# Context means taken from the linear context stage and made by ScalarE inside the retention stage

## The chip, the core and the metric

One core of a Trainium2 chip runs the whole program as one launch. The metric is the device time of that launch in microseconds (us); lower is better. TensorE is written PE in the profile (its weight loads PEld), VectorE DVE, ScalarE ACT, GpSimd POOL and SyncE, whose queue issues the DMAs, SP.

## The reference

The program is a decoder of four layers with twelve blocks over 16 sequences of 100 tokens with 256 features, all in float32. Two blocks matter here. They follow each other at the head of the program:

```python
# block 1, retention with 8 heads (q, k rotated; values and gate 1024 wide)
x = x + L0_attn_ref(_layernorm(x), Wq, Wk, Wv, Wg, Wo, gn_weight, gn_bias)
# block 2: a linear layer over [layernorm(x), mean of the context over its 361 rows]
x = x + L0_xattn_ref(_layernorm(x), ctx_1024, W, b)   # ctx_1024 is (16, 361, 256)
```

Block 2 joins the normalised rows of a sequence (100 x 256) with the mean of that sequence's context (256 numbers, the same for all 100 rows), multiplies by a 512 x 256 weight and adds a bias. Neither the contexts nor their means depend on x. The other ten blocks are not touched.

## The kernel before

The kernel works through the blocks as stages. `close_stage` puts a drain on TensorE, ScalarE, VectorE and GpSimd, each of which raises `stage_end`; `open_stage` makes all five queues wait for it. So a stage starts when the last of the four engines is through, and the loads that belong to a stage are issued only then. Each engine runs its own instructions strictly in the order in which they are written; semaphores tie the queues together. PSUM has four single banks, handed out in turn by `Turns.claim`, which waits until the bank's last user has emptied it.

**Retention** (`retention`, the first stage) takes one sequence per step and is skewed over `for n in range(B + 4)` on every engine. In step n TensorE makes scores and the values and gate of sequence n (`split_pairs`, L394), the output projection of sequence n-4 (L394 with L_Wo), the transposes of sequence n-3 (L495) and the eight head outputs of sequence n-1 (L505). ScalarE's step is: four evictions of values and gate (L531, L536), `split_hi` for the next sequence (L514), its part in the layer norm that the next block needs (`k.nxt.scalar(n - 4)`: two rows normalised in steps 8, 12 and 16 and, for the last group, 19, at L259; a transposed group copied out in steps 9, 13 and 17 at L332), and the copy of the first half of the transposes (`oT`, L547). VectorE and GpSimd do the group norm and the gating (L617 to L636, L659, L663) and VectorE adds the projection to x (L599). Steps 16 to 19 have no new sequence.

**The linear context stage** (`context_linear`) loads a weight `L_xattn_WT` (512 KB) and a bias row, then 16 contexts `ctxT` (361 KB each) in a ring of four tiles. VectorE sums each context over its 361 columns (L710), scales all 32 columns of sums by 1/361 (L712) and repeats each mean 100 times into `context_mean_spread` (L714). TensorE transposes the last group of normalised rows, waits for the weight and for the spread, and then does eight matmul instructions per sequence; VectorE adds the bias (L717) and the result (L720) and measures the rows for the next norm (L222, L224).

The wait that stands ahead of all matmuls of that stage:

```python
            pe.wait_ge(*w_loaded.at(1))
            pe.wait_ge(*spread_done.at(1))
            for b in range(B):
```

Of the kernel before, what the change touches and what calls it, by code (L numbers as in the profile page):

```python
# [91 lines left out]
class Core:  # L92
    def __init__(self, nc, A, stack):
# [11 lines left out]
        self.minus_half = sb("minus_half", [P, 2 * GB])  # L105
        pairs = [stack.enter_context(nc.psum_tensor(f"scores{i}", [P, 2, BANK], F32)) for i in range(2)]
# [34 lines left out]
class Stage:  # L141
# [15 lines left out]
    def sb(self, name, shape, dt=F32):  # L157
        self.core.n += 1
        return self.stack.enter_context(self.core.nc.sbuf_tensor(f"{name}_{self.core.n}", shape, dt))
# [243 lines left out]
def retention(k):  # L403
    nc = k.nc
    pe, act, dve, pool = nc.tensor, nc.scalar, nc.vector, nc.gpsimd
    with k.stage() as s:
# [21 lines left out]
        wo_loaded = s.loaded()  # L428
        hi_done, lo_done = s.flag("part_hi_done"), s.flag("part_lo_done")
# [5 lines left out]
        def sync():  # L435
            for (tile, n, c), sig in zip(whole, whole_loaded):
                nc.sync.dma_start(tile[:], k.A["L0_" + n][c * P:(c + 1) * P, :]).then_inc(sig.tick(), 16)
            nc.sync.dma_start(wo[:], k.A["L0_Wo"].rearrange("(c p) n -> p c n", p=P)).then_inc(wo_loaded.tick(), 16)

# [70 lines left out]
        def scalar():  # L510
# [4 lines left out]

            for i, (tile, n, c) in enumerate(whole):
                act.wait_ge(*whole_loaded[i].at(1))
                act.activation(vg[i // 2][0][:, c, :], tile[:], ACT.Copy).then_inc(hi_done.tick(), 1)
            k.cur.scalar_rest()
            split_hi(0)  # L520
            for n in range(B + 4):
# [18 lines left out]
                if n >= 4:  # L540
                    k.nxt.scalar(n - 4)
                if 3 <= n < B + 3:
                    b = n - 3
                    act.wait_ge(*one.full(("oT", b, 0)))
                    if b >= 2:
                        act.wait_ge(*one.full(("out", b - 2)))
                    act.activation(oT[b % 2][:, 0:4, :],  # L547
                                   one.tile(("oT", b, 0))[:, 0:GC].rearrange("p (c t) -> p c t", t=T),
                                   ACT.Copy).then_inc(one.free(("oT", b, 0)), 1)
# [119 lines left out]
def context_linear(k):  # L669
    nc = k.nc  # L670
    pe, act, dve, pool = nc.tensor, nc.scalar, nc.vector, nc.gpsimd
    with k.stage() as s:
        w, w_loaded = s.weight("L0_xattn_WT")
        bias, bias_loaded = s.row("L0_xattn_b")
        mean = s.sb("context_mean", [P, DC * B])
        spread = s.sb("context_mean_spread", [P, DC * B, T])
        ctx = s.ring("contextT", 4, [P, DC, S2])
        ctx_loaded = [s.loaded() for _ in ctx]
        summed, spread_done = s.flag("context_summed"), s.flag("mean_spread")
        one = Turns(k.singles)  # L680

        def sync():
            for b in range(B):
                if b >= 4:
                    nc.sync.wait_ge(*summed.at(b - 3))
                nc.sync.dma_start(ctx[b % 4][:], k.A["ctxT"][b]).then_inc(ctx_loaded[b % 4].tick(), 16)

        def tensor():
            k.cur.tensor_rest(one)
            pe.wait_ge(*w_loaded.at(1))  # L690
            pe.wait_ge(*spread_done.at(1))
            for b in range(B):
                bank = one.claim(pe, ("out", b))
                if b == GB * (NG - 1):
                    for c in range(DC):
                        pe.wait_ge(*k.cur.xnT_done(c))
# [9 lines left out]
        def vector():  # L706
            k.cur.vector_rest()
            for b in range(B):
                dve.wait_ge(*ctx_loaded[b % 4].at(b // 4 + 1))
                dve.tensor_reduce(mean[:, b * DC:(b + 1) * DC], ctx[b % 4][:], AX.X, ALU.add).then_inc(summed.tick(), 1)  # L710
            dve.wait_ge(*summed.at(B))
            dve.tensor_scalar(mean[:], mean[:], 1.0 / S2, None, ALU.mult).then_inc(k.dve_step.tick(), 1)  # L712
            dve.wait_ge(*k.dve_step.now())
            dve.tensor_copy(spread[:], mean[:].unsqueeze(2).broadcast_to([P, DC * B, T])).then_inc(spread_done.tick(), 1)  # L714
# [14 lines left out]
        sync(), tensor(), scalar(), vector(), gpsimd()  # L729
# [2708 lines left out]
```

## Time and profile before

| | us |
|---|---|
| median of 3 runs | 3839.18 (3837.24 to 3849.84) |
| the profiled execution, own time | 3845.21 |
| its span, first to last instruction | 3843.9 |
| retention, to the issue of the next stage's first load | 377.57 |
| linear context stage, to the issue of the next stage's first load | 377.57 to 444.71 |

Rows of the timeline read: start, length, engine, line, operation, output<-input, shapes, count, and in brackets how long the engine had been idle and what ended that. Rows of the chain of waits read: start, length, what the chain stood on. "issue" there is time for which the profile names no releaser.

### The profile page before, as it was taken

The page shows a single profiled execution, that of the slowest core. Times are in us where ns is not written, and L with a number is a line of the kernel's source. Part 1 is how long each engine was busy: PE and PEld are TensorE (multiplying, and loading weights), DVE is VectorE, ACT ScalarE, POOL GpSimd, SP SyncE. Part 2 cuts the span into 40 slices and gives each one's busy share as a digit, 9 for nine tenths or more (in the row PEclk, how much of TensorE's full clock was granted, in tenths as well). Part 3 has the DMA queues.
Part 4 walks back from the last instruction along what each step waited for, and adds up shares of the span by engine and source line. Part 5 has one row for each costly group of instructions (what it writes and reads, how often), then busy time and mean ns, then how long its engine had stood idle before and what let it go on. Part 6 is the DMA issues. An engine that isn't in the chain of part 4 may idle for free.

```text
span 3843.9 us, 67992 instructions
## 1 busy us (share of the span) xinstructions
PE 3045.4 (79%) x27044; PEld 2411.9 (63%) x27044; DVE 2050.5 (53%) x4881; ACT 1338.2 (35%) x3077; POOL 646.4 (17%) x512
## 2 busy tenths in 40 slices
PE   6997574888999997588788876825863869999996
PEld 3665474556888885355566664624862548788884
DVE  4566502555666666622567664552434655555554
ACT  1111032224444454311344443203431225555552
POOL 2333102001232222000000000031003003223231
PEclk9999687988999998788888887957985989999998
DMA  3000482001000000100100000023311010000000
GB/s 86 1 1 17 154 283 74 8 5 65 14 10 14 10 10 24 39 0 0 30 17 17 13 11 6 2 79 97 113 42 41 2 57 13 9 12 10 9 5 26
DMA packets 94151, 136.95 MB, mean 36 GB/s; under 512 B 14898, under 2 KB 72186, under 8 KB 93712
## 3 DMA queue, kind: packets, MB, share of 16 engines
q1 hardware_dynamic: 87696, 124.65, 10.3%
q0 software_dynamic: 6144, 7.96, 0.7%
q8 instruction: 219, 3.59, 0.4%
q14 instruction: 92, 0.75, 0.1%
HBM read 116.44 MB, written 18.02 MB: 35 GB/s over the span
## 4 chain that ended last, share of the span: by engine, by line
PE 61%; issue 14%; DVE 12%; ACT 5%; POOL 4%; DMA 3%; POOLq 1%; SPq 1%; ACTq 0%; DVEq 0%
PE bank L394 41%; PE bank L1622 4%; PE scores L1596 3%; PE scores L1219 3%; PE bank L1608 2%; PE bank L2017 2%; DVE neg_max L1272 1%; PE scores L1208 1%; PE bank L1248 1%; POOL L_expert_in L911 1%; DVE o L628 1%; PE scores L1985 1%; POOL gathered L927 1%; PE bank L1231 1%; POOL o L663 1%
## 5 line engine op out<-in xcount | busy, mean ns | idle before, releaser
L1870 POOL TENSOR_TENSOR probs<-probs,softmax_small 100x722 f32<-100x722 f32 x256 | 353.2, 1401 | 886.2 <-DVE softmax_small L1806 886.2
L394 PE MATMUL bank<-Wv_hi,context_hi_lo 128*128 128x512 f32 (+3 forms) x960 | 322.1, 383 | 44.8 <-DVE context_hi_lo L1742 35.5
L394 PE MATMUL bank<-context_hi_lo,Wk_hi 128*128 128x362 f32 x1152 | 316.4, 356 | 3.7 <-DVE probsT L2166 3.7
L252 POOL TENSOR_TENSOR rstd<-rstd,minus_half 100x4 f32<-100x4 f32 x56 | 57.8, 1033 | 1354.6 <-DVE rstd L234 1354.3
L394 PEld LDWEIGHTS bank<-context_hi_lo,Wk_hi 128*128 128x128 f32 x1152 | 200.4, 189 | 44.3 <-DVE probsT L2166 4.7
L394 PEld LDWEIGHTS bank<-Wv_hi,context_hi_lo 128*128 128x128 f32 (+1 forms) x960 | 174.5, 186 | 82.4 <-issue 51.5
L322 PE MATMUL bank<-ident,xn 100*128 100x100 f32 x384 | 58.8, 314 | 182.2 <-ACT xn L259 117.4
L1608 PE MATMUL bank<-ident,probs 100*128 100x100 f32 (+1 forms) x1536 | 173.0, 257 | 23.1 <-DVE kT L1765 12.6
L394 PE MATMUL bank<-context_hi_lo,Wk_lo 128*128 128x362 f32 x576 | 189.0, 328 | 0.0
L1608 PEld LDWEIGHTS bank<-ident,probs 100*128 100x128 f32 (+1 forms) x1536 | 158.3, 152 | 47.4 <-DVE kT L1765 16.0
L1711 ACT ACTIVATE probs<-probs,softmax_small 100x361 f32<-100x361 f32 x256 | 150.0, 589 | 101.6 <-DVE softmax_small L1795 101.6
L394 PE MATMUL bank<-Wv_lo,context_hi_lo 128*128 128x512 f32 (+3 forms) x480 | 181.2, 377 | 0.0
L1711 ACT ACTIVATE probs<-scores,softmax_small 100x361 f32<-100x361 f32 x256 | 141.3, 560 | 98.4 <-DVE softmax_small L1800 98.4
L1622 PE MATMUL bank<-probsT,values 128*64 128x100 f32 (+1 forms) x3072 | 161.6, 253 | 14.3 <-DVE probsT L1813 12.4
L322 PEld LDWEIGHTS bank<-ident,xn 100*128 100x128 f32 x384 | 48.1, 181 | 195.5 <-ACT xn L259 123.8
L1622 PEld LDWEIGHTS bank<-probsT,values 128*64 128x64 f32 (+1 forms) x3072 | 137.3, 137 | 47.4 <-issue 24.2
L1261 ACT ACTIVATE probsT<-scores 100x800 f32<-100x800 f32 (+2 forms) x90 | 79.3, 882 | 246.9 <-PE scores L1219 246.9
L259 ACT ACTIVATE xn<-x,rstd 100x256 f32<-100x256 f32 x96 | 52.4, 593 | 317.9 <-DVE rstd L241 317.9
L1272 DVE TENSOR_REDUCE neg_max<-scores 100x8 f32<-100x800 f32 (+2 forms) x90 | 94.3, 1048 | 122.0 <-PE scores L1219 121.5
L1596 PE MATMUL scores<-kT,qT 64*100 64x362 f32 x1536 | 158.6, 338 | 0.0
L2083 ACT ACTIVATE probs<-scores,neg_max 100x361 f32<-100x361 f32 x256 | 123.6, 564 | 96.7 <-DVE neg_max L2158 96.7
L1720 ACT ACTIVATE probsT<-bank 105x200 f32<-105x200 f32 x256 | 84.4, 338 | 205.9 <-PE bank L1608 205.7
(391 smaller groups left out, 7217.2 us busy)
## 6 DMA issues: line engine op xcount, KB each, us to landing
w<-in_L_ffn_W SPq DMA_DIRECT2D x32, 1024.0 KB, 10.3
contextT<-in_ctxT SPq DMA_DIRECT2D x64, 361.0 KB, 3.0
w<-in_L_ffn_moe_w SPq DMA_DIRECT2D x16, 1024.0 KB, 9.3
L_expert_in<-zero SPq DMA_DIRECT2D x8, 500.0 KB
expert_in<-L_expert_in SPq DMA_DIRECT2D x8, 500.0 KB
L_expert_out<-expert_out SPq DMA_DIRECT2D x8, 500.0 KB
L_xattn_Wq<-in_L_xattn_Wq SPq DMA_DIRECT2D x2, 1024.0 KB
L_xattn_Wo<-in_L_xattn_Wo SPq DMA_DIRECT2D x2, 1024.0 KB
```

The costliest lines, as they stand in the source:

```text
L322: ins = pe.transpose(bank.t[:, j * T:(j + 1) * T], k.xn[0:T, g * GB + j, c * P:(c + 1) * P], k.ident[0:T, 0:T])
L394: ins = pe.matmul(out, lhsT, rhs, start=(i == 0), stop=(i == len(pairs) - 1))
L1219: last[turned] = pe.matmul(self.scores_of(slot.t, n)[:, j, e * n:(e + 1) * n], fixed, moving, start=self.mask is None, stop=self.mask is N ...
L1261: act.activation(self.pT[step % 3][0:n, :, 0:n].rearrange("p (j e) t -> p j e t", e=2), self.scores_of(self.two.tile(("scoresT", step)), n ...
L1272: dve.tensor_reduce(self.top[step % 2][0:n, self.HD:2 * P - self.HD].rearrange("p (e x) -> p x e", e=2) [:, 0::self.STRIP, :], self.scores ...
L1596: ins = pe.matmul(slot.t[0:T, i, 0:S2 + 1], q[turn % QRING][rows, x, cols], kT[n % KRING][rows, y, :], start=(step == 0), stop=(step == 2))
L1608: ins = pe.transpose(bank.t[0:kn, (2 * j + i) * T:(2 * j + i + 1) * T], probs[n % 4][0:T, i, k0:k0 + kn], k.ident[0:T, 0:T])
L1622: ins = pe.matmul(bank.t[i * HD:(i + 1) * HD, 0:T], v[b % 2][0:kn, kc, (2 * u + i) * HD:(2 * u + i + 1) * HD], pT[n % 2][0:kn, kc, i, :], ...
L1711: ins = act.activation(p[0:T, i, :], source[:, i, :], ACT.Exp, bias=sm[0:T, 1, i:i + 1], scale=-1.0 if masked else 1.0, accum_out=sm[0:T, ...
L1720: act.activation(pT[n % 2][0:kn, KC - 1], one.tile(key)[0:kn, 0:2 * T].rearrange("p (i t) -> p i t", t=T), ACT.Copy).then_inc(one.free(key ...
L1870: pool.tensor_tensor(p, p, inv.unsqueeze(2).broadcast_to([T, 2, S2]), ALU.mult).then_inc(normalised.tick(), 1)
L2083: ins = act.activation(probs[n % 4][0:T, i, :], S[0:T, i, 0:S2], ACT.Exp, bias=top[n % 4][0:T, i:i + 1], scale=1.0)
```

## The change

The means move to the retention stage. The SP queue of that stage loads the 16 contexts behind its weights, two tiles deep; ScalarE, in each of steps 4 to 19, behind the norm's part and ahead of the `oT` copy, copies the two halves of one context (128 x 361) with scale 1/361 into a scratch tile, the sum going to `context_mean` through the accumulator output. The second copy waits for the first. `context_mean` is now kept for the whole program. The linear context stage loads no context and sums nothing: VectorE spreads the means in four parts, one per group of four sequences, and TensorE waits for a group's part ahead of that group.

```diff
--- before.py
+++ after.py
@@ -103,6 +103,7 @@
         self.mv = sb("mv", [P, B, 2])
         self.rstd = sb("rstd", [P, 3, B])
         self.minus_half = sb("minus_half", [P, 2 * GB])
+        self.context_mean, self.context_summed = sb("context_mean", [P, DC * B]), self.flag("context_summed")
         pairs = [stack.enter_context(nc.psum_tensor(f"scores{i}", [P, 2, BANK], F32)) for i in range(2)]
         singles = [stack.enter_context(nc.psum_tensor(f"bank{i}", [P, BANK], F32)) for i in range(4)]
         self.pairs = [Bank(t, sem(f"scores{i}_full"), sem(f"scores{i}_free")) for i, t in enumerate(pairs)]
@@ -426,6 +427,8 @@
         whole_loaded = [s.loaded() for _ in whole]
         wo = s.sb("L0_Wo", [P, VC, D])
         wo_loaded = s.loaded()
+        ctx, ctx_copy = s.ring("contextT", 2, [P, DC, S2]), s.sb("context_copy", [P, S2])
+        ctx_loaded = [s.flag(f"mean_context_loaded{i}", 16) for i in range(2)]
         hi_done, lo_done = s.flag("part_hi_done"), s.flag("part_lo_done")
         rotated, parts_done = s.flag("rotated"), s.flag("rotary_parts_done")
         gn_eps, gn_rstd = s.flag("gn_var_eps"), s.flag("gn_rstd_done")
@@ -436,6 +439,10 @@
             for (tile, n, c), sig in zip(whole, whole_loaded):
                 nc.sync.dma_start(tile[:], k.A["L0_" + n][c * P:(c + 1) * P, :]).then_inc(sig.tick(), 16)
             nc.sync.dma_start(wo[:], k.A["L0_Wo"].rearrange("(c p) n -> p c n", p=P)).then_inc(wo_loaded.tick(), 16)
+            for b in range(B):
+                if b >= 2:
+                    nc.sync.wait_ge(*k.context_summed.at(DC * (b - 1)))
+                nc.sync.dma_start(ctx[b % 2][:], k.A["ctxT"][b]).then_inc(ctx_loaded[b % 2].tick(), 16)
 
         def tensor():
             def rotary(g):
@@ -513,6 +520,15 @@
                     act.wait_ge(*one.full(("g", b - 2, 1)))
                 act.activation(xp[b % 2][:, 0], k.xnT[:, :, b * T:(b + 1) * T], ACT.Copy).then_inc(hi_done.tick(), 1)
 
+            def context_mean(b):
+                act.wait_ge(*ctx_loaded[b % 2].at(b // 2 + 1))
+                for c in range(DC):
+                    if b or c:
+                        act.wait_ge(*k.context_summed.now())
+                    act.activation(ctx_copy[:], ctx[b % 2][:, c, :], ACT.Copy, scale=1.0 / S2,
+                                   accum_out=k.context_mean[:, b * DC + c:b * DC + c + 1]
+                                   ).then_inc(k.context_summed.tick(), 1)
+
             for i, (tile, n, c) in enumerate(whole):
                 act.wait_ge(*whole_loaded[i].at(1))
                 act.activation(vg[i // 2][0][:, c, :], tile[:], ACT.Copy).then_inc(hi_done.tick(), 1)
@@ -539,6 +555,7 @@
                         split_hi(b + 1)
                 if n >= 4:
                     k.nxt.scalar(n - 4)
+                    context_mean(n - 4)
                 if 3 <= n < B + 3:
                     b = n - 3
                     act.wait_ge(*one.full(("oT", b, 0)))
@@ -672,25 +689,16 @@
     with k.stage() as s:
         w, w_loaded = s.weight("L0_xattn_WT")
         bias, bias_loaded = s.row("L0_xattn_b")
-        mean = s.sb("context_mean", [P, DC * B])
-        spread = s.sb("context_mean_spread", [P, DC * B, T])
-        ctx = s.ring("contextT", 4, [P, DC, S2])
-        ctx_loaded = [s.loaded() for _ in ctx]
-        summed, spread_done = s.flag("context_summed"), s.flag("mean_spread")
+        spread, spread_done = s.sb("context_mean_spread", [P, DC * B, T]), s.flag("mean_spread")
         one = Turns(k.singles)
-
-        def sync():
-            for b in range(B):
-                if b >= 4:
-                    nc.sync.wait_ge(*summed.at(b - 3))
-                nc.sync.dma_start(ctx[b % 4][:], k.A["ctxT"][b]).then_inc(ctx_loaded[b % 4].tick(), 16)
 
         def tensor():
             k.cur.tensor_rest(one)
             pe.wait_ge(*w_loaded.at(1))
-            pe.wait_ge(*spread_done.at(1))
             for b in range(B):
                 bank = one.claim(pe, ("out", b))
+                if b % GB == 0:
+                    pe.wait_ge(*spread_done.at(b // GB + 1))
                 if b == GB * (NG - 1):
                     for c in range(DC):
                         pe.wait_ge(*k.cur.xnT_done(c))
@@ -705,13 +713,10 @@
 
         def vector():
             k.cur.vector_rest()
-            for b in range(B):
-                dve.wait_ge(*ctx_loaded[b % 4].at(b // 4 + 1))
-                dve.tensor_reduce(mean[:, b * DC:(b + 1) * DC], ctx[b % 4][:], AX.X, ALU.add).then_inc(summed.tick(), 1)
-            dve.wait_ge(*summed.at(B))
-            dve.tensor_scalar(mean[:], mean[:], 1.0 / S2, None, ALU.mult).then_inc(k.dve_step.tick(), 1)
-            dve.wait_ge(*k.dve_step.now())
-            dve.tensor_copy(spread[:], mean[:].unsqueeze(2).broadcast_to([P, DC * B, T])).then_inc(spread_done.tick(), 1)
+            for g in range(NG):
+                part = slice(g * GB * DC, (g + 1) * GB * DC)
+                dve.tensor_copy(spread[:, part, :], k.context_mean[:, part].unsqueeze(2).broadcast_to([P, GB * DC, T])
+                                ).then_inc(spread_done.tick(), 1)
             dve.wait_ge(*bias_loaded.at(1))
             for b in range(B):
                 dve.tensor_tensor(k.x[0:T, b, :], k.x[0:T, b, :], bias[0:T, :], ALU.add).then_inc(k.dve_step.tick(), 1)
@@ -726,7 +731,7 @@
             for b in range(B):
                 k.nxt.gpsimd(b)
 
-        sync(), tensor(), scalar(), vector(), gpsimd()
+        tensor(), scalar(), vector(), gpsimd()
 
 
 class Router:
```

## Rows read from the trace of the kernel before

**Rows 1.** The page's first part: busy time of each engine.

```profile
PE 3045.4 (79%) x27044; PEld 2411.9 (63%) x27044; DVE 2050.5 (53%) x4881; ACT 1338.2 (35%) x3077; POOL 646.4 (17%) x512
```

**Rows 2.** The chain of waits where the two stages meet.

```profile
376.42 0.60 ACT xn L259
377.01 0.53 ACTq L129
...
377.57 3.64 DMA L_xattn_WT<-in_L_xattn_WT
381.20 24.70 issue
```

**Rows 3.** Timeline of the linear context stage, all engines.

```profile
379.30 0.57 DVE L341 COPY xnT<-bank 128x400 f32<-128x400 f32 x1 [2.27 <-PE bank L322]
...
403.98 1.83 DVE L714 COPY context_mean_spread<-context_mean 128x3200 f32<-128x3200 f32 x1
...
405.90 2.00 PE L394 MATMUL bank<-L_xattn_WT,xnT 128*100 128x256 f32 x4 [26.71 <-issue]
...
409.71 0.42 DVE L720 TENSOR_TENSOR x<-x,bank 100x256 f32<-100x256 f32 x1 [3.58 <-PE bank L394]
...
410.78 1.03 PE L394 MATMUL bank<-L_xattn_WT,context_mean_spread 128*100 128x256 f32 x4
```

**Rows 4.** Costliest groups between 377.5 and 444.5 us; busy us, mean ns, idle before.

```profile
L710 DVE TENSOR_REDUCE context_mean<-contextT 128x2 f32<-128x722 f32 x16 | 14.4, 905 | 9.5 <-DMA contextT<-in_ctxT 9.4
```

**Rows 5.** Windows: length, busy time and count per engine, clock, DMA share, GB/s.

```profile
0.00:37.50 37.50, 6.39 (x33) 5.20 (x33) 19.01 (x57) 11.59 (x18) 4.27 (x8) 1.00 0.77 218
...
377.50:405.90 28.40, 1.59 (x8) 1.32 (x9) 17.06 (x20) 0.51 (x2) 0.00 (x0) 0.50 0.72 230
405.90:417.00 11.10, 11.10 (x41) 8.26 (x42) 5.78 (x18) 0.00 (x0) 0.18 (x1) 0.80 0.00 0
```

**Rows 6.** Timeline of ScalarE in a common step of retention.

```profile
189.41 0.50 ACT L547 ACTIVATE oT<-bank 128x400 f32<-128x400 f32 x1 [2.94 <-PE bank L495]
193.93 0.60 ACT L531 ACTIVATE v<-bank 100x512 f32<-100x512 f32 x1 [4.02 <-PE bank L394]
```

**Rows 7.** Timeline of retention around step 8, whose norm part is long.

```profile
218.92 0.60 ACT L531 ACTIVATE v<-bank 100x512 f32<-100x512 f32 x1
...
220.11 0.40 PE L394 MATMUL bank<-Wv_hi,xnT_hi_lo 128*100 128x512 f32 x1
...
229.37 0.81 PE L495 MATMUL bank<-ident,o 100*128 100x100 f32 x4 [1.84 <-DVE x L599]
```

**Rows 8.** Timeline of the last steps of retention.

```profile
352.43 5.34 PE L394 MATMUL bank<-L_Wo,oT 128*100 128x256 f32 x16 [7.31 <-ACT oT L547]
...
358.84 0.50 ACT L547 ACTIVATE oT<-bank 128x400 f32<-128x400 f32 x1 [0.18 <-PE bank L495]
...
361.12 0.41 DVE L599 TENSOR_TENSOR x<-x,bank 100x256 f32<-100x256 f32 x1
...
363.30 5.03 PE L394 MATMUL bank<-L_Wo,oT 128*100 128x256 f32 x16 [1.15 <-DVE oT L608]
```

**Rows 9.** ScalarE elsewhere: with accumulator, plain copy, table load.

```profile
904.00 0.60 ACT L1711 ACTIVATE probs<-probs,softmax_small 100x361 f32<-100x361 f32 x1 [2.55 <-DVE softmax_small L1795]
904.50 0.19 ACT L1711 ACTIVATION_READ_ACCUMULATOR probs<-probs,softmax_small 100x1 f32 x1
...
L1685 ACT ACTIVATE kT<-bank 128x362 fp32r<-128x362 f32 x128 | 60.9, 476 | 38.9 <-PE bank L394 38.2
...
L536 ACT ACT_TABLE_LOAD x1 | 1.3, 1283 | 0.0
```

**Rows 10.** The chain of waits at the start of a later stage.

```profile
2939.61 5.60 DMA L_Wqk<-in_L_Wqk
```

**Rows 11.** L_Wo, the last load of retention: issue, and time to landing.

```profile
L438 SPq DMA_DIRECT2D L_Wo<-in_L_Wo x1: 434/434/434, 15.7 to 15.7; - x1
...
DMA to landing us min/median/max: 18.8/18.8/18.8
```

## The prediction, made before the changed kernel ran

> **What bounds the kernel now.** I read the busy times first. TensorE works 79% of the span and ScalarE a third of it [rows 1], so TensorE sets most of the time, ScalarE has room on average, and a stretch in which TensorE idles is worth its full length. The chain of waits shows such a stretch. The linear context stage opens at 377.57 us with the issue of its weight, which lands 3.64 us later, at 381.20; then comes 24.70 us for which the chain names no work ("issue") [rows 2]. The timeline says what it is: TensorE's first matmul starts at 405.90 after 26.71 us idle, and the only thing that ends just ahead of it is VectorE's spread of the means, 403.98 + 1.83 = 405.81 [rows 3]. Before the spread stand 16 sums of 905 ns, 14.4 us of work, with 9.4 us of waiting for contexts between them [rows 4], and over the whole stretch the DMA engines run at 230 GB/s while TensorE is busy for 1.59 of 28.4 us at a granted clock of 0.50 [rows 5]. So the end of this wait is set by loads and sums that do not depend on x. Once it runs, the stage is paced by TensorE: VectorE's add waits for it (3.58 us for the first, cold result) [rows 3].
>
> **What goes.** The 16 context loads, 16 sums, the scaling of the sums and the single spread leave the stage's head. What is late next is the weight: TensorE waits for it first, and it is there at 381.20. VectorE ends its part of the last transposes at 379.30 + 0.54 = 379.84 (the row's 0.57 less some overlap) [rows 3]. The first of four spreads is a quarter of a 1.83 us copy, 0.46 plus a fixed part, I take 0.5: ready at 380.4, 0.8 us ahead of the weight. All four end at about 381.9, the bias add of sequence 0 at 382.3, and the first result cannot be there before 381.25 + 3.8 = 385.1 by the row of 409.71 against 405.90. So the spread and the bias add cost nothing; without that cover they would cost 0.5 to 1. First matmul at 381.25 in place of 405.90: **-24.65**.
>
> The weight's landing has one other near row, 5.60 us for a weight of the same 512 KB at the start of a later stage [rows 10]. I take 3.64, the row of this very load, behind which only the bias now queues instead of the bias and four contexts. The other end is kept: 0 to +2.0.
>
> **The clock.** TensorE runs at 0.50 of its clock (1.2 GHz) during the wait and climbs back only during its work: 0.80 on average over 405.9 to 417 [rows 5]. Its first three groups of four matmuls take 410.78 - 405.90 = 4.88 us. A warm group takes 1.03 with overlap, about 0.87 from start to start, so three would take 2.6: the cold start costs 2.3. After the change the gap ahead of it is 2 us behind the transposes, not 26.7, but the transposes run at 0.50 too. I take -0.5 between 0 and -2.3.
>
> **What ScalarE takes on.** Per step two copies of 128 x 361 with the sum read out. No row has that form. A plain copy of 362 columns is 476 ns [rows 9]. With accumulator (an Exp with a bias tile) it is 0.60, and its read-out starts 0.50 after it and takes 0.19, so 0.69 for one [rows 9]. The first gives 0.48 - 0.10 + 0.19 = 0.57 for one and, as the second waits for the first, about 1.2 for the pair; the second gives 1.38 and a little for the wait, 1.45. Copy is the nearer row: 1.2 per step, 19.2 us in all, against 14.4 for VectorE's sums. Where does it lie?
>
> Common steps: ScalarE stands idle 2.94 us ahead of its copy of oT and 4.02 us ahead of its next value copy [rows 6]. 1.2 fits into the first. Cost 0; without cover it would be 1.2 a step.
>
> Steps 8 and 12, where two normalised rows come first: ScalarE is late already, its value copy at 218.92 follows with no idle time [rows 7]. Now oT's copy ends near 220.1 instead of 218.9. Its PSUM bank is the one that TensorE claims for the second half of the values, started at 220.11 [rows 7]. By the order of claims that start slips by up to 0.4. But TensorE idles 1.84 us at 229.37 for VectorE's add to x [rows 7], and that chain (group norm, GpSimd, VectorE) takes nothing from ScalarE in between. Absorbed: 0, bound 0.8 for both steps.
>
> Step 16: TensorE waits 7.31 us for just this copy, until 352.43 [rows 8]. The projection moves 1.2 later, so do the transposes behind it. What they wait for next is VectorE's add at 361.12 [rows 8], which VectorE reaches late by its own work; the projection then ends at 359.0, 2.1 us ahead of it. In step 17 the copies at 358.84 [rows 8] move by 2.4 to end at about 361.8, still ahead of 363.30, the start of the next projection, which VectorE's half of oT releases. Absorbed: 0, bound +1.2. There is a chance of a gain: that projection takes 5.03 us for 16 matmuls, cold in part, where 16 at the warm pace above (0.87 for four) take 3.5, and TensorE now has a shorter gap ahead of it. Bound -1.5; taken as 0.
>
> Step 19: nothing covers it. The last norm rows of ScalarE start at 376.42, its drain follows and opens the next stage at 377.57 [rows 2]. The last pair goes between the two: **+1.2**, bound 1.45. The ring does not hold it up: context 15 is issued once pair 13 is done, near 361, more than 14 us ahead, and even a larger load lands in 5.60 [rows 10].
>
> The SP queue: 16 issues behind L_Wo. The last 14 wait for a pair, and behind them on that queue is only the next stage, which waits for all engines anyway. The first two, 722 KB, come behind L_Wo, which is issued at 15.7 and lands 18.8 us later, long before its first use in step 4 [rows 11]. If they took bandwidth from the loads ahead, at 218 GB/s [rows 5] that is 3.4 us at most. I take 0: the loads that the first steps need are issued well ahead of both.
>
> **Sum:** -24.65 - 0.5 + 1.2 = -24.0. In the profiled execution 3845.21 - 24.0 = 3821.2, of which the span is 1.3 less. That execution lies 6.0 above the median of the runs, so the median goes from 3839.18 to 3815.2.
>
> **The rivals.** (a) *The means land on TensorE's path in every step.* ScalarE becomes what retention waits for. For it: step 16 waits for ScalarE's copy. Against: the idle times in a common step [rows 6]. Price 16 x 1.2 = 19.2, left -5.5: 3833.7. The Trainium skill, ScalarE: Activation LUTs, section "Rules for kernel authors", speaks for this side: it sends adds and multiplies to VectorE and away from ScalarE. By it this is 19.2 us of ScalarE's time for 14.4 of VectorE's; the trace agrees that the engine is the slower one here, but says that its time is free.
>
> (b) *A table switch, the slower side.* If the copy with accumulator wanted another table than Silu, each step would load two, 1.28 each [rows 9]: 3.8 a step. That is above the 2.94 of idle; with all of it on the path, 61 - 24.65 = +36: 3875. It decides for slower from (24.65 + 11.5) / 16 = 2.3 us per step. Against it: copies, Silu and the normalisation alternate in retention with a single load at L536 [rows 9].
>
> (c) *The weight comes late*, 5.60 in place of 3.64 [rows 10]: -22.0, 3817.2.
>
> (d) *A quarter of the spread is not a quarter of its time.* At 1.83 each VectorE is busy to 387.2, 2.1 past the first result, and the start slips 0.4: about -21, 3818.
>
> (e) *The change does not bring the start forward*, because something other than the spread holds TensorE, as the chain names no releaser. Then only the +1.2 is left: 3840.4. Against: 405.81 and 405.90.
>
> **How the numbers follow.** Chances: forecast 0.80, (c) 0.08, (d) 0.04, (a) 0.04, (e) 0.02, (b) 0.02. A measurement of this kernel tells about 0.3%, 11.5 us, from no change. Faster by more than that: the forecast, (c) and (d), 0.92. Within: (a) and (e), 0.06. Slower: (b), 0.02. Low end: the lowest run 3837.24 - 24.65 + 1.2 - 2.3 - 1.5 = 3810.0. High end: the profiled execution 3845.21 - 24.65 + 1.45 + 2.0 + 1.2 = 3825.2. The range 3810 to 3825 holds the forecast, (c) and (d), so it stands for the likeliest case too.
>
> **What the profile after would show.** The first matmul of the linear stage about 3.7 us behind the issue of L_xattn_WT, released by the weight. Four spreads of about 0.5 us, no sums. Pairs of copies with two read-outs, 1.2 us, in steps 4 to 19 with no table load. The common step of retention no longer than before, and a wait of ScalarE ahead of oT shorter by the pair. The start of the linear stage 1.2 us later than 377.57. Wrong it would be if retention's steps grew, if the weight or the spread were late, or if a clock level changed over a later stretch that the change does not touch.

## The result, and the profile after

The changed kernel took 3819.02 us (median of 6 runs, 3808.53 to 3825.95), the kernel before 3838.89 (6 runs, 3833.81 to 3849.84) in the same comparison. The ratio is 0.9939 with a 95% interval of 0.9920 to 0.9958. A second series of 6 runs of the changed kernel gave 0.9932 (0.9915 to 0.9949). That is 23 to 26 us of 3839; the forecast was 24.0. The median alone fell by 19.9. Single executions of either kernel lie up to 17 us apart, so the ratios are worth more than the medians, and the profiles more than either: in them the stage can be measured by itself.

The page and the chain of waits of the changed kernel, where the two stages meet (start, length, what the chain stood on):

```profile
PE 3052.4 (80%) x27044; PEld 2415.8 (63%) x27044; DVE 2034.9 (53%) x4867; ACT 1358.6 (36%) x3141; POOL 646.1 (17%) x512
```

```profile
377.91 0.59 ACT xn L260
378.50 0.49 ACT context_copy L528 x2
379.02 0.51 ACT context_copy L528
...
379.70 1.61 PE bank L323 x8
...
383.44 10.93 PE bank L395 x40
```

The 24.70 us of "issue" of [rows 2] are gone. In their place the chain runs from ScalarE's last norm row over its last pair of copies and its drain into the transposes. ScalarE's busy share rose by one point, TensorE's too.

The timeline of the same place:

```profile
379.67 0.38 SPq L177 DMA_DIRECT2D L_xattn_WT<-in_L_xattn_WT  x1
...
381.89 2.02 DVE L718 COPY context_mean_spread<-context_mean 128x800 f32<-128x800 f32 x4
...
383.42 1.26 PEld L395 LDWEIGHTS bank<-L_xattn_WT,xnT 128*100 128x100 f32 x4 [2.43 <-DMA L_xattn_WT<-in_L_xattn_WT]
383.42 2.03 PE L395 MATMUL bank<-L_xattn_WT,xnT 128*100 128x256 f32 x4 [2.13 <-DVE context_mean_spread L718]
```

The weight is issued at 379.67, 2.10 later than before [rows 2]. The first matmul starts at 383.42, 22.48 sooner than at 405.90 [rows 3]. From the opening of the stage to its first matmul it is 3.75 in place of 28.33. The matmul's row names the spread as its releaser, but the four spreads are 2.02 us long in all and the first, the only one that this matmul needs, ended at about 382.46 (one by itself takes 0.57, see below). The weight, 3.64 behind its issue in [rows 2], would be there at 383.31, and TensorE's weight load of the same moment names it. The three further profiles of this kernel name the weight in both rows; one is shown below.

The stretches of the stage, as in [rows 5], in the changed kernel:

```profile
378.00:384.00 6.00, 2.17 (x10) 1.73 (x11) 2.61 (x7) 2.09 (x7) 0.00 (x0) 0.50 0.32 107
384.00:390.00 6.00, 6.00 (x21) 4.37 (x20) 2.27 (x7) 0.00 (x0) 0.00 (x0) 0.70 0.00 0
390.00:421.00 31.00, 26.08 (x133) 19.49 (x131) 24.02 (x76) 4.86 (x10) 4.28 (x4) 1.00 0.00 1
```

The clock is at 0.50 up to the first matmuls and climbs during them. Over the 6 us from the first matmul on it averages 0.65, against 0.62 in the kernel before: it starts as cold as before, though the gap ahead is only 2 us and not 27.

The new work in a common step of retention (ScalarE alone), to be read beside [rows 6]:

```profile
199.56 0.50 ACT L528 ACTIVATE context_copy<-contextT 128x361 f32<-128x361 f32 x1
199.96 0.19 ACT L528 ACTIVATION_READ_ACCUMULATOR context_copy<-contextT 128x1 f32 x1
200.18 0.51 ACT L528 ACTIVATE context_copy<-contextT 128x361 f32<-128x361 f32 x1
200.59 0.19 ACT L528 ACTIVATION_READ_ACCUMULATOR context_copy<-contextT 128x1 f32 x1
202.61 0.51 ACT L564 ACTIVATE oT<-bank 128x400 f32<-128x400 f32 x1 [1.82 <-PE bank L502]
207.15 0.60 ACT L547 ACTIVATE v<-bank 100x512 f32<-100x512 f32 x1 [4.04 <-PE bank L395]
```

The pair takes 1.22 us from 199.56 to 200.78. The wait ahead of oT's copy shrank from 2.94 to 1.82, the wait ahead of the value copy is 4.04 as before, and so is the step.

### The profile page after: what moved, and what is told of

It is laid out like the page before. It is cut to its first block, busy times and chain, and to the rows that moved or that the text cites. A ratio compares the mean times of both kernels' runs of the same rounds, so it can differ in the third digit from the quotient of the medians.

```text
span 3824.7 us, 68060 instructions
## 1 busy us (share of the span) xinstructions
PE 3052.4 (80%) x27044; PEld 2415.8 (63%) x27044; DVE 2034.9 (53%) x4867; ACT 1358.6 (36%) x3141; POOL 646.1 (17%) x512
## 3 DMA queue, kind: packets, MB, share of 16 engines
q8 instruction: 219, 3.59, 0.4%
## 4 chain that ended last, share of the span: by engine, by line
PE 59%; issue 15%; DVE 12%; ACT 5%; POOL 5%; DMA 3%; POOLq 1%; SPq 1%; ACTq 0%; DVEq 0%
PE bank L395 40%; PE bank L1627 4%; PE scores L1601 3%; PE scores L1224 3%; PE bank L1613 2%; PE bank L2022 2%; PE scores L1213 1%; DVE neg_max L1277 1%; PE bank L1253 1%; DVE o L645 1%; POOL L_expert_in L916 1%; PE scores L1990 1%; POOL o L680 1%; POOL gathered L932 1%; POOL gn_small L676 1%
## 5 line engine op out<-in xcount | busy, mean ns | idle before, releaser
L1627 PE MATMUL bank<-probsT,values 128*64 128x100 f32 (+1 forms) x3072 | 161.0, 253 | 14.4 <-DVE probsT L1818 12.5
```

Of the source, the lines that this page charges most:

```text
L1627: ins = pe.matmul(bank.t[i * HD:(i + 1) * HD, 0:T], v[b % 2][0:kn, kc, (2 * u + i) * HD:(2 * u + i + 1) * HD], pT[n % 2][0:kn, kc, i, :], ...
```

## The experiments

Each ratio is to the kernel before, measured on the same chip, with its 95% interval. Line numbers (L) are those of each kernel; "..." in a diff marks lines left out. "Head outputs" are the 16 matmuls onto `scores` in each step of retention. In steps 9 and 13 TensorE waits for VectorE's add to x ahead of the last transposes before them. "Opening" is the issue of the linear stage's weight, or, where that load was moved, the start of the transposes 0.03 us behind it.

**The changed kernel again.** No edit. The opening stood 2.1 us late in the first profile and the pair explains about half of it.

> The changed kernel once more, unaltered. What is asked: retention opened the next stage 2.1 us later than before (379.67 against 377.57), of which the last pair of copies explains 1.3. Theory A (clock): the rest is where TensorE's granted clock happened to fall, above all the eight head outputs of step 13, which took 3.33 us instead of 1.91 at a clock of 0.56. Then this profile has that group at another length or place, the stages behind the linear one differ by a few us up or down from the last profile, and the linear stage itself stays at 42.4 us from its weight's issue to the next stage's first issue. Theory B (the pairs cost): the 3.33 is there again in step 13 and the issue of the linear stage's weight stands at 379.7 within 0.3. Time: a ratio to before of 0.994 within 0.002, as the first six runs gave.

Measured: ratio 0.9932 (0.9915 to 0.9949). The stage took 42.40 us from opening to the next stage's opening, 42.43 in the first profile. The first matmul now names its releaser:

```profile
384.03 1.26 PEld L395 LDWEIGHTS bank<-L_xattn_WT,xnT 128*100 128x100 f32 x4 [2.31 <-DMA L_xattn_WT<-in_L_xattn_WT]
```

The head outputs of step 13 were slow again, 3.47 us, and the weight was issued at 380.41, where theory B asked for 379.7 within 0.3. So theory A did not get what it asked for, and B got half of it; the kernels below were read for it too.

**The pair ahead of the norm's part.**

```diff
                 if n >= 4:
-                    k.nxt.scalar(n - 4)
                     context_mean(n - 4)
+                    k.nxt.scalar(n - 4)
```

> The pair of copies stands ahead of the norm's part in ScalarE's step instead of behind it. It then lies in the waits for VectorE's rstd (6.0 us in steps 8 and 12, 13.4 in step 16, 7.2 in step 19). Theory A (only the last pair lies on the path): ScalarE's drain follows its last norm row as before, the next stage opens 1.15 us after that row's start instead of 2.27, so 1.1 to 1.3 us sooner than in the changed kernel; oT's copy of step 16 comes 1.2 sooner, and that gives nothing, as VectorE's add is what comes next, or even loses the 1.4 us that the projection of sequence 14 gained from a warm clock (5.03 before, 3.67 after). Theory B (the pairs of steps 8, 12 and 16 cost too): another 1 to 2 us fall away in those steps. In time about 1 us of 3820, below what the ratio can show; the verdict comes from the profile.

Measured: ratio 0.9925 (0.9909 to 0.9941). The end of retention in this kernel:

```profile
372.82 0.50 ACT L528 ACTIVATE context_copy<-contextT 128x361 f32<-128x361 f32 x1
...
380.13 1.09 ACT L260 ACTIVATE xn<-x,rstd 100x256 f32<-100x256 f32 x2 [6.09 <-DVE rstd L242]
381.28 0.38 SPq L177 DMA_DIRECT2D L_xattn_WT<-in_L_xattn_WT  x1
```

The opening follows the last norm row's start by 1.15 us, as before the change [rows 2]; in the changed kernel it is 2.27 (377.40 to 379.67). So the last pair costs 1.12 on the path, and this order saves it. ScalarE is no longer late in step 9: its value copy starts at 219.11, against 218.92 in the old kernel [rows 7] and 220.70 in the changed one. Still the head outputs of step 13 took 3.62 us here, and the scores behind them were slow too: this cannot come from a late ScalarE. The opening is late for that reason, and because the projection of step 18 took 5.23 us instead of 3.67, as I had said it might. The whole cannot be told from the changed kernel by time.

**Weight and bias loaded early**, behind L_Wo, in tiles held over both stages.

```diff
             nc.sync.dma_start(wo[:], ...).then_inc(wo_loaded.tick(), 16)
+            nc.sync.dma_start(k.xw[:], k.A["L0_xattn_WT"]...).then_inc(k.xw_loaded.tick(), 16)
+            nc.sync.dma_start(k.xb[0:T, :], k.A["L0_xattn_b"]...).then_inc(k.xb_loaded.tick(), 16)
...
-        w, w_loaded = s.weight("L0_xattn_WT")
-        bias, bias_loaded = s.row("L0_xattn_b")
+        w, bias = k.xw, k.xb
...
```

> The linear stage's weight and bias are loaded in retention behind L_Wo (their tiles held across both stages); everything else as in the changed kernel. In the changed kernel the first matmul starts 3.75 us after the weight's issue; the profile names VectorE's spread as its releaser, but the first spread ended 0.96 us sooner. Theory A (the weight is the last to come, as predicted): TensorE now starts 0.9 to 1.0 us sooner, 2.8 us after the stage opens, behind the first spread. Theory B (the spread holds it, all of it or its semaphore): the start stays at 3.7 us after the stage opens. Loss to watch: the two further loads at the head, 612 KB, may delay retention's first work, by 0 after both theories.

Measured: ratio 0.9930 (0.9913 to 0.9947). The stage opens at 378.10 in this kernel:

```profile
378.10 1.29 PEld L323 LDWEIGHTS bank<-ident,xn 100*128 100x128 f32 x8 [5.38 <-ACTq L130]
...
380.29 2.02 DVE L720 COPY context_mean_spread<-context_mean 128x800 f32<-128x800 f32 x4
...
381.01 2.00 PE L395 MATMUL bank<-linear_W,xnT 128*100 128x256 f32 x4 [1.31 <-DVE context_mean_spread L720]
```

The first matmul comes 2.91 behind the opening, 0.7 to 0.8 sooner than in the two profiles above (3.59 and 3.72 behind the transposes; I had expected 0.9 to 1.0), and the wait ahead of it, now 1.31, ends with the first spread. Theory A holds: in the changed kernel the weight is the last to come, by under 1 us. The step-13 outputs took 1.91 here.

**All three**: both edits above, and the first spread ahead of VectorE's part of the transposes.

```diff
-            k.cur.vector_rest()
             for g in range(NG):
+                if g == 1:
+                    k.cur.vector_rest()
```

> Pair ahead of the norm, weight and bias loaded in retention, and the first spread ahead of VectorE's last part of the transposes. Theory: the stage opens 1.2 us sooner than in the changed kernel, the first spread is ready about 0.6 us after the stage opens, hidden behind the transposes of 1.6 us, and the first matmul starts about 1.7 to 2.0 us after the opening in place of 3.75. Together 3 us sooner at the first matmul, of which the cold clock may take back up to 1: TensorE has then less of a gap but the same climb. Time: ratio 0.993 to before, 0.999 to the changed kernel. The rival: the stage's length is set behind the first matmul (VectorE's chain of adds and norms), then the stage from opening to end shortens by less than 1.

Measured: ratio 0.9928 (0.9909 to 0.9946). The first matmul comes 1.37 behind the opening, sooner than the 1.7 to 2.0 that I had expected:

```profile
379.30 0.58 DVE L721 COPY context_mean_spread<-context_mean 128x800 f32<-128x800 f32 x1 [0.55 <-ACTq L130]
...
379.33 1.58 PE L323 MATMUL bank<-ident,xn 100*128 100x100 f32 x8 [3.85 <-ACTq L130]
...
380.70 1.92 PE L395 MATMUL bank<-linear_W,xnT 128*100 128x256 f32 x4
```

The stage took 40.1 us from opening to the next opening against 42.4, so the sooner start is kept to its end, contrary to the rival. By ratio it is level with the changed kernel: 3.4 us, 1.1 for the pair and 2.3 in the stage, are below what six runs show. It is the version to prefer on the profile, not one shown faster.

**The loads stay, the sums shrink** (in the kernel before; each sum over 2 of 361 columns, so the means are not the reference's).

```diff
-                dve.tensor_reduce(mean[...], ctx[b % 4][:], AX.X, ALU.add)
+                dve.tensor_reduce(mean[...], ctx[b % 4][:, :, 0:2], AX.X, ALU.add)
```

> The kernel before, with each sum taken over 2 of the 361 columns (the means are then wrong): the 16 loads stay, the sums shrink from 905 ns to about 0.1. How is the 24.65 us made up? Theory A (the loads alone hold the wait nearly as long): the last context lands where it did, near 402.8 in the old profile, so the spread comes 1 to 2 us sooner and the kernel gains 1 to 2, within noise. Theory B (the sums hold it): 14.4 us of sums fall away and the kernel gains 10 to 14, ratio 0.997.

**The sums stay, 12 of 16 loads go** (in the kernel before; sequences 4 to 15 take the means of contexts 0 to 3).

```diff
-            for b in range(B):
-                if b >= 4:
-                    nc.sync.wait_ge(*summed.at(b - 3))
-                nc.sync.dma_start(ctx[b % 4][:], ...)
+            for b in range(4):
+                nc.sync.dma_start(ctx[b][:], ...)
...
-                dve.wait_ge(*ctx_loaded[b % 4].at(b // 4 + 1))
+                if b < 4:
+                    dve.wait_ge(*ctx_loaded[b].at(1))
```

> The kernel before, with only the first four contexts loaded and all 16 sums taken from these four tiles (the means of sequences 4 to 15 are then wrong): 12 loads gone, sums stay. Theory A (loads and sums each hold the wait): the sums start at the same 385, then run without gaps, 16 x 0.88 = 14.1, so the first matmul starts at about 401.5 in place of 405.9, a gain of 4 to 5. Theory B (the loads hold it): the start comes at about 392. With loads_stay: if each part alone gives under 5 of 24.65, the gain needs both to leave, as the change does.

Measured, both: ratios 0.9992 (0.9984 to 1.0001) and 0.9981 (0.9972 to 0.9991), 3.1 and 7.3 us. The timeline of the two, above the break the kernel that keeps the loads, below it the one that keeps the sums:

```profile
400.29 0.16 DVE L710 TENSOR_REDUCE context_mean<-contextT 128x2 f32<-128x4 f32 x1 [0.86 <-DMA contextT<-in_ctxT]
...
402.62 2.00 PE L394 MATMUL bank<-L_xattn_WT,xnT 128*100 128x256 f32 x4 [23.61 <-issue]
...
384.13 13.32 DVE L709 TENSOR_REDUCE context_mean<-contextT 128x2 f32<-128x722 f32 x16 [4.16 <-DMA contextT<-in_ctxT]
...
399.63 2.00 PE L394 MATMUL bank<-L_xattn_WT,xnT 128*100 128x256 f32 x4 [20.34 <-issue]
```

With sums of 0.16 us VectorE waits for a context 16 times and the last lands at 400.3: the first matmul is at 402.62. With 16 sums in a row, 13.3 us, it is at 399.63. From its opening to the next one the linear stage takes 63.91 and 60.55 us in these two kernels (377.39 to 441.30 and 377.66 to 438.21), against 66.95 on average in three profiles of the kernel before: 3.0 and 6.4 less, 9.4 together, of the 24.5 that the change takes away. I had expected 1 to 2 and 4 to 5. Each part alone hides behind the other; the gain came from taking both.

**Each copy made twice.**

```diff
                 for c in range(DC):
...
+                    act.activation(ctx_copy[:], ctx[b % 2][:, c, :], ACT.Copy, scale=1.0 / S2,
+                                   accum_out=spare[...]).then_inc(spare_summed.tick(), 1)
+                    act.wait_ge(*spare_summed.now())
                     act.activation(ctx_copy[:], ctx[b % 2][:, c, :], ACT.Copy, scale=1.0 / S2,
```

> The changed kernel with each copy made twice, the other sum into a spare tile, so ScalarE takes on 2.5 us a step instead of 1.26. Theory A (ScalarE's slack hides the pairs but the last): common steps stay at 12.5 us, as 2.5 is less than the 2.94 of idle; step 19 costs a further 1.3 at the stage's end; steps 8 and 12 delay a bank by a further 1.3, up to 1 us each of it absorbed by TensorE's wait of 1.8 for VectorE; step 16 a further 1.3, absorbed if the projection still ends ahead of VectorE's add, with 0.1 of room left. In all 1.3 to 3.5 us slower than the changed kernel. Theory B (each pair is on TensorE's path): 16 x 1.26 = 20 us slower, ratio to before 0.999.

Measured: ratio 0.9930 (0.9918 to 0.9943), no slower than the changed kernel, where I had expected 1.3 to 3.5 us more. From the last norm row's start to the opening it is 3.58 us (375.64 to 379.22), 1.31 more than with one pair, as expected. The common steps did not grow: 12.5 us each from one step's head outputs to the next. Timeline of steps 9, 13 and 16 to 19:

```profile
221.09 0.47 PE L395 MATMUL bank<-Wv_hi,xnT_hi_lo 128*100 128x512 f32 x1 [1.21 <-ACT oT L569]
...
229.03 0.56 PE L503 MATMUL bank<-ident,o 100*128 100x100 f32 x4 [0.44 <-DVE x L621]
229.43 1.91 PE L513 MATMUL scores<-v,decayed 100*100 100x128 f32 x16
...
310.62 0.56 PE L503 MATMUL bank<-ident,o 100*128 100x100 f32 x4 [0.44 <-DVE x L621]
...
353.80 6.29 PE L395 MATMUL bank<-L_Wo,oT 128*100 128x256 f32 x16 [9.76 <-ACT oT L569]
...
363.31 0.48 ACT L569 ACTIVATE oT<-bank 128x400 f32<-128x400 f32 x1
...
363.89 3.67 PE L395 MATMUL bank<-L_Wo,oT 128*100 128x256 f32 x16 [2.43 <-ACT oT L569]
...
379.22 0.38 SPq L177 DMA_DIRECT2D L_xattn_WT<-in_L_xattn_WT  x1
```

Here the projection of sequence 14 waits for ScalarE's oT (2.43), where before and in the changed kernel it waits for VectorE's (1.15 and 1.14). From the last head outputs to the opening it is 37.10 us, against 34.10 to 34.14 in four profiles of the changed kernel: the second pair does cost 3.0 us in the last steps, which is below what the ratio can show. Part of it came back sooner. In step 9 TensorE waits 1.21 us for ScalarE's oT and so comes late to the wait for VectorE's add, which is then 0.44 us and not 1.8; its clock stays full, and the head outputs take 1.91 us instead of 3.4 to 3.6. In step 13 the wait is 0.44 too, and no fall follows. A delay that only moves the start of a wait costs nothing, and here it saved the clock.

**The sums by VectorE, in retention**, one context per step.

```diff
-                    context_mean(n - 4)
...
                     k.nxt.vector(b)
+                    dve.wait_ge(*ctx_loaded[b % 2].at(b // 2 + 1))
+                    dve.tensor_reduce(k.context_mean[...], ctx[b % 2][:], AX.X, ALU.add)
```

> The same move, but with VectorE making the sums, one context per step behind its norm part (905 ns for a sequence, and one scaling at the end), ScalarE as before. By the rule of the Trainium skill, ScalarE: Activation LUTs, section Rules for kernel authors, adds belong on VectorE, and 0.9 is less than 1.26. Theory A (what counts is whose time is free): retention's chain of group norm runs over VectorE and GpSimd; in the last four steps and wherever that chain is what TensorE waits for (steps 8, 9, 12, 13), each sum adds its 0.9, so 5 to 9 us slower than the changed kernel, up to 14.4 if all steps pay; the linear stage keeps its gain. Theory B (the engine with the shorter operation): no slower than the changed kernel, or 0.4 us faster.

Measured: ratio 0.9966 (0.9953 to 0.9978), so 10 to 13 us slower than the same move on ScalarE (0.9939 and 0.9932). From step 16 on:

```profile
360.79 0.89 DVE L620 TENSOR_REDUCE context_mean<-contextT 128x2 f32<-128x722 f32 x1
...
361.61 0.56 DVE L631 COPY oT<-bank 128x400 f32<-128x400 f32 x1
...
362.31 6.60 PE L395 MATMUL bank<-L_Wo,oT 128*100 128x256 f32 x16 [7.53 <-DVE oT L631]
...
390.29 0.38 SPq L177 DMA_DIRECT2D L_xattn_WT<-in_L_xattn_WT  x1
```

Each sum of 0.9 us stands ahead of VectorE's oT copy, and TensorE's projection waits for that copy. The common steps stay at 12.5 us here too; what grows is the way from step 5 to 6, from 8 to 10 and from 12 to 14, and the last four steps. The linear stage opens at 390.29, 10.6 later than in the first profile with ScalarE. More than the 5 to 9 that I gave, within the 14.4. By the Trainium skill, ScalarE: Activation LUTs, section "Rules for kernel authors", the adds should have stayed on VectorE. The trace agrees for the operation by itself, 0.89 us against 1.22 for the pair, and not for the whole: the shorter operation was on the engine without room.

**Both kernels twice more**, one profile each, for the fall of the clock in step 13.

> The kernel before, profiled once more. In four of six profiles with the change so far TensorE's clock fell in the short wait of step 13 of retention, which made the head outputs of that step 3.3 to 3.6 us instead of 1.91, and in none of three profiles without it. Theory A (this is no effect of the change): it also appears in some profile of the old kernel, and is missing in some of the new one. Theory B (the change brings it): never in the old kernel, nearly always in the new. The opening of the linear stage is 377.6 within 0.5 without such a fall, about 379.2 with it. The wait for the spread stays at 28.3 us from the opening to the first matmul.

> As old_a: the kernel before, profiled once more, for the same question.

> The changed kernel, profiled once more, for the same question. Theory A: the fall of the clock in step 13 is there in about half of such profiles; without it the linear stage opens near 378.7 (377.6 and the 1.1 of the last pair), with it near 380.3. Theory B: it is there. Opening to first matmul 3.6 to 3.8 us, opening to the next opening 42.4, in both cases. The two stages behind the expert layers take either 835 or 843 to 846 us together, as in the profiles of all kernels so far, old or new.

> As new_a: the changed kernel, profiled once more, for the same question.

Measured: 3834.18 and 3836.79 us for the old, 3806.32 and 3815.85 for the changed kernel. The openings were 376.56 and 376.23 in the old, 1.0 and 1.4 us sooner than I had expected, and 375.95 without the fall (expected 378.7) and 380.12 with it (expected 380.3) in the changed. The two stages behind the expert layers took 834 to 836 us in these four and in the second profile of the changed kernel, and 843 and 845 in the first profile of either kernel. The head outputs of step 13 took 1.91 and 1.91 in the old, 1.91 and 3.25 in the changed. First the place in the first profile of the changed kernel and its clock, then in the one without the fall (columns as in [rows 5]):

```profile
312.40 0.86 PE L502 MATMUL bank<-ident,o 100*128 100x100 f32 x4 [1.77 <-DVE x L616]
...
313.05 3.33 PE L512 MATMUL scores<-v,decayed 100*100 100x128 f32 x16
...
312.40:316.30 3.90, 3.90 (x20) 3.77 (x20) 1.53 (x4) 0.00 (x0) 1.83 (x1) 0.56 0.33 95
```

```profile
310.36 0.37 PEld L502 LDWEIGHTS bank<-ident,o 100*128 100x128 f32 x4 [1.93 <-DVE x L616]
...
310.76 1.91 PE L512 MATMUL scores<-v,decayed 100*100 100x128 f32 x16
...
309.90:312.70 2.80, 2.34 (x22) 2.20 (x24) 1.95 (x6) 0.07 (x1) 2.29 (x1) 1.00 0.46 135
```

The wait is the same, 1.77 and 1.74 us; the clock is 0.56 on average in one, with stretches at 0.50, and 1.00 in the other. Over all profiles with that wait (1.74 to 1.92 us, so without the doubled copies and the sums by VectorE) the fall was there in 5 of 7 with the means in retention and in none of 5 without. It came in 5 of the 6 in which the transposes ahead of the head outputs start at 312.07 or later, and in none of the 6 in which they start sooner. All six late ones have the means in retention; of the early ones only new_a has (310.36), and weight_early is late (312.47) without the fall. So the fall is not a fixed price of the change, but five old profiles and one new cannot tell a late start from the change itself.

The old kernel knows the same fall elsewhere. In step 9, behind a wait of the same length, the head outputs took 3.37 to 3.58 us in all 12 of these profiles, the five without the change included.

The start in step 13 is set ahead of the first pair of copies, which comes at 132 to 135 us. By the head outputs of step 2 the five profiles of the old retention lie at 112.16 to 113.69, the eight with the pairs at 112.27 to 115.12. Whether the contexts' two loads at the head make a late start likelier is open: the first value copy is 0.93 us sooner to 1.03 later than in the first old profile with them (8 profiles), 1.09 sooner to 0.00 without (5).

## Why the prediction was right, point by point

**The wait and what is late next: right.** Opening to first matmul: 28.33 less 24.65 is 3.68; measured 3.75, 3.62, 3.49 and 3.49 in four profiles of the changed kernel (383.42, 384.03, 379.44 and 383.61 against their openings). The weight landed near the 3.64 that I took (3.58 in the second profile) and not the 5.60 of [rows 10], so rival (c) falls. The spread had a larger fixed part than 0.5 allows, 0.57, and needed its cover: with the weight loaded early it is what TensorE waits for.

**The cold start: wrong.** I gave -0.5 for it. From the first matmul to the next opening it was 38.8, 39.0 and 39.3 us in three profiles before (405.90 to 444.71 in the first) and 38.7, 38.8, 39.4 and 38.7 after. Nothing that can be told from zero came back, where I had taken -0.5. The transposes and the 2 us behind them leave the clock where 27 us of idling left it.

**The pair: right, a little large.** I gave 1.2, and up to 1.45. A pair is 1.22 long and 1.12 of it lies on the path in step 19, as two orders of the same work show. Of the two near rows in [rows 9] the plain copy was the nearer one: the copies are 0.49 to 0.51, the read-outs 0.19.

**The slack in retention: right where it counted.** Common steps: nothing, as said. Steps 8 and 12: behind step 8 the weight load of the value matmuls waited 0.34 us for ScalarE's oT, but the matmuls themselves started only 0.04 later than before, counted from the first value matmul of that step (I gave up to 0.4). TensorE made that up in its wait for VectorE, 1.77 instead of 1.84 us. Step 16: the projection waits 8.44 instead of 7.31 for ScalarE, and VectorE's add behind it did not wait. The timeline of both places in the changed kernel:

```profile
220.31 0.48 ACT L564 ACTIVATE oT<-bank 128x400 f32<-128x400 f32 x1
...
220.70 0.59 ACT L547 ACTIVATE v<-bank 100x512 f32<-100x512 f32 x1
...
220.85 0.16 PEld L395 LDWEIGHTS bank<-Wv_hi,xnT_hi_lo 128*100 128x100 f32 x1 [0.34 <-ACT oT L564]
...
230.10 0.56 PE L502 MATMUL bank<-ident,o 100*128 100x100 f32 x4 [1.77 <-DVE x L616]
...
355.93 5.83 PE L395 MATMUL bank<-L_Wo,oT 128*100 128x256 f32 x16 [8.44 <-ACT oT L564]
...
363.48 0.41 DVE L616 TENSOR_TENSOR x<-x,bank 100x256 f32<-100x256 f32 x1
...
363.95 0.56 PE L502 MATMUL bank<-ident,o 100*128 100x100 f32 x4 [1.16 <-DVE x L616]
...
365.66 3.67 PE L395 MATMUL bank<-L_Wo,oT 128*100 128x256 f32 x16 [1.14 <-DVE oT L625]
```

The last row is the gain that I had kept as a bound at -1.5 and taken as 0: the projection of step 18 took 3.67 us instead of the 5.03 of [rows 8]. The reason is the one given there, a shorter wait ahead of it. This is the wait in the kernel before:

```profile
361.59 0.56 PE L495 MATMUL bank<-ident,o 100*128 100x100 f32 x4 [2.78 <-DVE x L599]
```

The pair moves the start of that wait for VectorE's add and not its end. It is 2.73 to 2.78 us in the five profiles with the old retention, where the projection takes 5.03 to 5.09, and at most 1.75 in the seven in which it takes 3.67. The eighth with the pairs on ScalarE, mean_first, has a wait of 2.59 and a projection of 5.23. So the most likely value of that term was -1.4; it was left at 0, and it more than pays for the last pair.

**What was not in the sum: the fall of the clock in step 13**, 1.6 us in four profiles and 3.2 in one (the next value copies against those of the step before), nothing in new_a. That a wait of under 2 us could cost the clock is nowhere in the sum, for step 13 or for any other.

**The sum.** From the three old profiles to the four of the changed kernel the opening moved from 377.57, 376.56 and 376.23 to 379.67, 380.41, 375.95 and 380.12, on average +2.3, where I had 1.2. Of the 2.3, 1.3 is there already when the transposes of step 13 start, and stems from ahead of the first pair; 1.2 is the fall of the clock, 1.6 in three of the four; the last pair and the warm projection together give -0.3. The stage shrank from 67.14, 66.99 and 66.72 to 42.43, 42.40, 42.90 and 42.23 us, on average -24.5, where I had -25.15. Together -22.2 for the two stages, against a forecast of -24.0. That the ratios come within about 2 us of the forecast is in part luck: the terms that I missed (-1.4 for the warm projection, +1.2 for the fall of the clock, +0.5 for the cold start) and the late starts partly cancel, and the other stages add their own variation. The rest of the 23 to 26 us of the ratios lies in the variation of stages that the change does not touch: from the opening of the expert stage to the end those seven profiles took 3399, 3389 and 3393 us without the change and 3403, 3389, 3386 and 3392 with it.

**The rivals.** (a), every pair on the path, falls with the doubled copies: 2.5 us a step left the common steps at 12.5 and cost 3.0 us in the last four steps, where this rival asks for 20 in all. (b), table loads: ScalarE has 64 instructions more than before (3141 against 3077), 32 copies and 32 read-outs, so no load was added. (d), the spreads: 0.57 for one by itself and 2.02 for all four, not 1.83 each. (e): the start came forward.

## What to carry to other kernels

Work that does not depend on the data of its stage is worth what it holds up, and its parts hide each other: here taking away 12 of the 16 loads alone gave 6 us, shrinking the sums alone 3, moving both 24.5. Put such work on the engine that waits for others, ahead of the wait and not behind the last instruction of a stage, even if another engine does it in less time. Look at every wait that the added work moves: one that starts later and ends at the same time is shorter, and that alone was worth 1.4 us here. Measure a small change in its stage: the stage's length repeats to 0.7 us while the whole varies by 17.

## What the runs showed of the hardware

A plain ScalarE copy of 128 x 361 with the sum taken is two instructions, 0.50 and 0.19 us, which overlap by 0.09. Behind a wait of 1.74 to 1.92 us TensorE's granted clock dropped to 0.50 (1.2 GHz), so that 16 matmuls took 3.3 to 3.6 instead of 1.9 us, in 12 of 12 profiles in step 9 and in 5 of 12 in step 13; behind a wait of 0.44 us it stayed full in both. A gap of 2 us behind eight cold transposes left TensorE no warmer than one of 27 us: 0.65 and 0.62 on average over the 6 us that followed.
